# Layer norm's subtraction on GpSimd, its evacuation on DVE, and one-hot rows made eight at a time

**Trace summary.** One profiled execution on the slowest core, in us unless ns is written; L12 is line 12 of the kernel. 1 busy time (PEld: TensorE's weight loads), 2 busy tenths in 40 slices (PEclk: granted clock), 3 DMA queues, 4 the chain that ended last, 5 costly groups with the idle time before them and its releaser, 6 DMA issues.

```text
span 3921.7 us, 61953 instructions; the slowest of 8 cores (3846.0 to 3921.7 us)
## 1 busy us (share of the span) xinstructions
PE 3683.6 (94%) x22882; PEld 2192.4 (56%) x22882; DVE 1324.9 (34%) x1785; ACT 1918.7 (49%) x2583; POOL 552.9 (14%) x567
## 2 busy tenths in 40 slices
PE   4499999999999979999999999999998999999978
PEld 3344444444444435666666666666666666666633
DVE  6667777777777782000000000000000000000047
ACT  8578888888888865222222222222222222222234
POOL 0000000000000011121211212112121111112133
PEclk9999999999999999999999999999999999999989
DMA  8999999999999995173381172172634514511287
GB/s 226 176 114 111 120 114 114 115 117 112 113 112 114 109 143 168 39 180 63 60 215 46 38 210 44 28 210 44 155 88 65 181 36 70 183 29 39 80 272 266
DMA packets 264578, 462.66 MB, mean 118 GB/s; under 512 B 127905, under 2 KB 144289, under 8 KB 256034
## 3 DMA queue, kind: packets, MB, share of 16 engines
q0 software_dynamic: 133744, 336.35, 50.5%
q1 hardware_dynamic: 130546, 122.34, 13.1%
HBM read 1047.80 MB, written 190.32 MB: 316 GB/s over the span
## 4 chain that ended last, share of the span: by engine, by line
PE 79%; DMA 8%; DVE 7%; issue 4%; ACT 2%; POOL 0%; DVEq 0%; ACTq 0%; SPq 0%; POOLq 0%
PE psO L747 26%; PE psH L730 25%; PE psS L658 9%; PE psA L672 9%; DMA W2r<-w_scr,idxw 5%; PE psP L595 5%; DVE rec L1162 3%; PE psP L629 2%; PE psS L776 2%; DMA xt<-x 1%; ACT exp L859 1%; DVE Qbuf L1072 1%; DVE z_sb L1070 1%; DVE xl L920 1%; DMA cxT<-ctx_scr 1%
## 5 line engine op out<-in xcount | busy, mean ns | idle before, releaser
L872 ACT ACTIVATE hb<-psH,bt 128x256 bf16<-128x256 f32 x1248 | 583.3, 473 | 1637.8 <-PE psH L730 1629.2
L859 ACT ACTIVATE exp<-psS,cst 128x1024 bf16<-128x1024 f32 x1024 | 1118.6, 1113 | 172.0 <-PE psS L658 150.9
L747 PE MATMUL psO<-W2r,hb 128*128 128x512 bf16 x4992 | 1119.7, 383 | 36.7 <-DMA W2r<-w_scr,idxw 26.8
L730 PE MATMUL psH<-xsT,W1r 128*128 128x256 bf16 x9984 | 1116.1, 273 | 10.9 <-issue 10.9
L730 PEld LDWEIGHTS psH<-xsT,W1r 128*128 128x128 bf16 x9984 | 977.0, 98 | 157.4 <-issue 11.4
L747 PEld LDWEIGHTS psO<-W2r,hb 128*128 128x128 bf16 x4992 | 492.1, 99 | 607.1 <-issue 61.3
L1187 DVE TENSOR_TENSOR ysb<-psO,bt 128x1024 bf16<-128x1024 f32 x78 | 95.5, 1225 | 2132.0 <-PE psO L747 2132.0
L658 PE MATMUL psS<-Qbuf,Kbuf 128*128 128x512 bf16 x2048 | 612.3, 381 | 13.1 <-issue 5.2
L672 PE MATMUL psA<-exp,vaug 128*128 128x512 bf16 x2048 | 612.6, 381 | 0.4 <-ACT exp L859 0.4
L1162 DVE RECIPROCAL rec<-psA 64x256 f32<-64x256 f32 x256 | 437.5, 1734 | 79.4 <-PE psA L672 75.2
L672 PEld LDWEIGHTS psA<-exp,vaug 128*128 128x128 bf16 x2048 | 200.5, 98 | 245.5 <-issue 7.7
(11 more groups left out here) (136 smaller groups left out, 1603.8 us busy)
## 6 DMA issues: line engine op xcount, KB each, us to landing
w_scr<-w POOLq DMA_DIRECT2D x64, 2048.0 KB, 161.7
ys_scr<-ysb SPq DMA_DIRECT2D x39, 512.0 KB
xt<-x SPq DMA_DIRECT2D x32, 512.0 KB, 6.2
xo<-x SPq DMA_DIRECT2D x8, 2048.0 KB, 11.9
out<-ot SPq DMA_DIRECT2D x32, 512.0 KB
xn_scr<-xh SPq DMA_DIRECT2D x32, 256.0 KB, 7.1
ctx_scr<-ctx_buf SPq DMA_DIRECT2D x16, 512.0 KB, 12.5
cxT<-ctx_scr SPq DMA_DIRECT2D x8, 1024.0 KB, 9.8
```

What stands on the lines that cost most here:

```text
L730: mm = pe.matmul(psH[n % NPH][:, 0:BLK], W1r[c % 4][:, dt * 1024 + ft * 128: dt * 1024 + (ft + 1) * 128], xsT[k % 2][:, dt * BLK:(dt + 1) ...
L747: mm = pe.matmul(psO[rt][:, half * 512:(half + 1) * 512], hb[c % 3][:, ft * BLK + rt * 128: ft * BLK + (rt + 1) * 128], W2r[c % 4][:, ft * ...
L859: act.activation(exp_sb[n % 3][:], psS_[n % 2][:], AF.Exp, bias=cst[:, 1:2]).then_inc(a_exp, 1)
L872: act.activation(hb[c % 3][:, ft * BLK:(ft + 1) * BLK], psH[n % NPH][:, 0:BLK], AF.Relu, bias=bt[k % 2][:, f:f + 1]).then_inc(a_h, 1)
```

**Starting point.**

- time, median of 3: 3927.38 us (3926.79 to 4032.91)
- profiled execution, its time: 3923.19 us
- its span, slowest core (core 5): 3921.7 us
- spans of the eight cores: 3846.0 to 3921.7 us
- busy: TensorE, ScalarE, DVE, GpSimd: 94%, 49%, 34%, 14%
- DMA engines' share from 100 to 150 us (layer norm): 0.87
- DMA engines' share from 400 to 1480 us (attention): 0.99

**Computes.**

```python
xn = layernorm(x)                                  # x: 16 x 2048 x 1024, f32
q, k, vv = heads(xn @ Wq.T), heads(xn @ Wk.T), heads(xn @ Wv.T)     # 16 heads of 64
scores = q k^T + q R^T + u k^T + v R^T             # R: sin/cos of the relative position
s = softmax(scores) @ vv                           # 2048 x 2048 per head
s = s.reshape(...) @ Wo.T + bo
w, sel = top_k(xn @ Wg, 2); w = softmax(w)         # 8 experts
f = sum_k w_k * (relu(xn @ W1[sel_k] + b1) @ W2[sel_k] + b2)        # 1024 -> 4096 -> 1024
out = x + s * silu(f)
```

**Modification.** The subtraction goes to GpSimd's instruction stream, between its DMA issues; the four last ones stand behind the casts 0 to 3 of W1 and W2. The evacuation of the low part goes from ScalarE to DVE, one tile later than the high part's. The one-hot operands are made in 8 rounds of 8 instead of 16 rounds of 4, by 4 instructions with broadcast operands each; two rounds are in the last pair but one, the others are spread over the last pair, as are the rounds of `invert`.

```diff
+NHG = 2 * NTT // 8
+HOT_AT = ((NU - 2, 44), (NU - 2, 54), (NU - 1, 4), (NU - 1, 7), (NU - 1, 11), (NU - 1, 14), (NU - 1, 19), (NU - 1, 22))
+INV_AT = (2, 5, 9, 12, 16, 19, 24, 27)
...
         @block.gpsimd
-            gp.wait_ge(a_xnf, 4)
+            def lo_part(g):
+                gp.wait_ge(a_xnf, g + 1)
+                if g >= 2:
+                    gp.wait_ge(t_lo, g - 1)
+                gp.tensor_tensor(xl[g % 2][:], xnf[g % 2][:], xh[g % 3][:], ALU.subtract).then_inc(p_xl, 1)
+
+            for g in range(0, 4):
+                lo_part(g)
             (cast of Wk)
-            gp.wait_ge(a_xnf, 11)
+            for g in range(4, 11):
+                lo_part(g)
             (cast of Wq)
-            gp.wait_ge(a_xnf, 18)
+            for g in range(11, 18):
+                lo_part(g)
             (casts of half of Wv)
-            gp.wait_ge(a_xnf, NTT - 4)
+            for g in range(18, 28):
+                lo_part(g)
             gp.dma_start(out=wvbf_hbm, in_=wvT_d).then_inc(d_wvbf, 16)
             for n in range(NE * 4):
                 e, fq = n // 4, n % 4
+                if n == 4:
+                    for g in range(28, NTT):
+                        lo_part(g)
...
         @block.scalar
-            def lo_evac(g):
-                act.wait_ge(t_lo, g + 1)
-                if g >= 2:
-                    act.wait_ge(t_gate, g - 1)
-                act.activation(loT[g % 2][:], psL[g % 2], AF.Copy).then_inc(a_lo, 1)
...
         @block.vector
-            def lo_part(g): (subtraction, and the evacuation of tile g - 1's high part)
+            def hi_evac(g):
+                v.wait_ge(t_hi, g + 1)
+                v.tensor_copy(xnT3[:, :, g * 128:(g + 1) * 128],
+                              psX[g % 2].rearrange("p (dt t) -> p dt t", dt=NDT)).then_inc(v_hi, 1)
+
+            def lo_evac(g):
+                v.wait_ge(t_lo, g + 1)
+                if g >= 2:
+                    v.wait_ge(t_gate, g - 1)
+                v.tensor_copy(loT[g % 2][:], psL[g % 2]).then_inc(v_lo, 1)
...
                 if g >= 1:
-                    lo_part(g - 1)
+                    hi_evac(g - 1)
+                if g >= 2:
+                    lo_evac(g - 2)
...
             def one_hot(r):
-                if r >= 4:
-                    v.wait_ge(t_inv, r - 3)
-                for e in range(4 * r, 4 * r + 4):
-                    (three tensor_scalar: 128 x 128, 128 x 78, 128 x 78)
+                if r >= 2:
+                    v.wait_ge(t_inv, r - 1)
+                h3 = hot3[:, (r % 2) * 8:(r % 2) * 8 + 8, :]
+                es_ = slice(8 * r, 8 * r + 8)
+                g0 = (8 * r) % NTT
+                v.tensor_tensor(h3[:, :, 128 + NSL:HOT], iota[:, 0:NSL].unsqueeze(1).to_broadcast([128, 8, NSL]),
+                                slot[2][:, es_].unsqueeze(2).to_broadcast([128, 8, NSL]),
+                                ALU.is_equal).then_inc(v_eq, 1)
+                v.tensor_tensor(h3[:, :, 0:128], iota.ap().unsqueeze(1).to_broadcast([128, 8, 128]),
+                                slot[1][:, es_].unsqueeze(2).to_broadcast([128, 8, 128]), ALU.is_equal)
+                v.wait_ge(v_eq, 2 * r + 1)
+                v.tensor_tensor(h3[:, :, 128:128 + NSL], h3[:, :, 128 + NSL:HOT],
+                                rtab[:, C_TT + g0:C_TT + g0 + 8].unsqueeze(2).to_broadcast([128, 8, NSL]),
+                                ALU.mult).then_inc(v_eq, 1)
+                v.wait_ge(v_eq, 2 * r + 2)
+                v.tensor_scalar(h3[:, :, 128 + NSL:HOT], h3[:, :, 128 + NSL:HOT], rtab[:, C_IOB:C_IOB + 1], None,
+                                ALU.mult).then_inc(v_hot, 1)
...
-                if U == NU - 1 and r == 0:
+                if U == NU - 2 and r == 36:
                     step = decode(step)
-                if U == NU - 1 and r < 2 * NTT // 4:
-                    one_hot(r)
-                if U == NU - 1 and r == 2 * NTT // 4 + 1:
+                if (U, r) in HOT_AT:
+                    one_hot(HOT_AT.index((U, r)))
+                if U == NU - 1 and r == INV_AT[-1] + 2:
                     step = row_list(step)
```

More of the change, by code:

```diff
@@ L157, in build @@
         v_stat = sem("v_stat")
-        v_xl = sem("v_xl")
+        p_xl = sem("p_xl")
         v_dif = sem("v_dif")
@@ L168, in build @@
         v_hi = sem("v_hi")
-        a_lo = sem("a_lo")
+        v_lo = sem("v_lo")
         t_gate = sem("t_gate")
@@ L184, in build @@
         v_hot = sem("v_hot")
+        v_eq = sem("v_eq")
         t_inv = sem("t_inv")
@@ L544, in lo_transpose @@
             def lo_transpose(g):
-                pe.wait_ge(v_xl, g + 1)
+                pe.wait_ge(p_xl, g + 1)
                 if g >= 2:
-                    pe.wait_ge(a_lo, g - 1)
+                    pe.wait_ge(v_lo, g - 1)
                 for dt in range(NDT):
@@ L570, in _ @@
                               wg_hl[:, dt * 16:(dt + 1) * 16], start=(dt == 0), stop=False)
-                pe.wait_ge(a_lo, g + 1)
+                pe.wait_ge(v_lo, g + 1)
                 for dt in range(NDT):
@@ L677, in invert @@
                 pe.wait_ge(v_hot, r + 1)
-                for e in range(4 * r, 4 * r + 4):
+                for e in range(8 * r, 8 * r + 8):
                     o = (e % 16) * HOT
@@ L712, in _ @@
                     attend(n)
-                    if U == NU - 1 and r < 2 * NTT // 4:
-                        invert(r)
+                    if U == NU - 1 and r in INV_AT:
+                        invert(INV_AT.index(r))
                     while nxt is not None and spent < target(U + 1, r):
@@ L810, in _ @@
                     act.wait_ge(t_hi, g - 2)
-                    act.wait_ge(v_xl, g - 2)
+                    act.wait_ge(p_xl, g - 2)
                 act.activation(xh[g % 3][:], xt[g % 4][:], AF.Identity, bias=r[:, 2:3], scale=r[:, 1:2]).then_inc(a_xh, 1)
                 if g >= 2:
-                    act.wait_ge(v_xl, g - 1)
+                    act.wait_ge(p_xl, g - 1)
                 act.activation(xnf[g % 2][:], xt[g % 4][:], AF.Identity, bias=r[:, 2:3],
                                scale=r[:, 1:2]).then_inc(a_xnf, 1)
-                if g >= 1:
-                    lo_evac(g - 1)
-            lo_evac(NTT - 1)
             def evac_v0(jt, count):
@@ L910, in _ @@
             xnT3 = xnT.ap().rearrange("p (dt t) -> p dt t", dt=NDT)
-            def lo_part(g):
-                v.wait_ge(a_xnf, g + 1)
-                if g >= 2:
[L915 to L920, removed]
+            def hi_evac(g):
[4 more added lines that the diff above has]
+                v.wait_ge(t_lo, g + 1)
+                if g >= 2:
+                    v.wait_ge(t_gate, g - 1)
+                v.tensor_copy(loT[g % 2][:], psL[g % 2]).then_inc(v_lo, 1)
             for g in range(NTT):
@@ L937, in _ @@
                 if g >= 1:
-                    lo_part(g - 1)
[L939 to L942, removed]
+                    hi_evac(g - 1)
+                if g >= 2:
+                    lo_evac(g - 2)
+            hi_evac(NTT - 1)
+            lo_evac(NTT - 2)
+            lo_evac(NTT - 1)
             SH = [128, NTT, NE]
@@ L1112, in decode @@
                 return step + 3
+            hot3 = vaug[0][:, 0:16 * HOT].rearrange("p (e c) -> p e c", c=HOT)
             def one_hot(r):
@@ L1117, in one_hot @@
                     v.wait_ge(t_av, UPU * (NU - 2))
-                if r >= 4:
-                    v.wait_ge(t_inv, r - 3)
[L1120 to L1128, removed]
+                if r >= 2:
[15 more added lines that the diff above has]
+                                ALU.mult).then_inc(v_hot, 1)
             def row_list(step):
-                v.wait_ge(t_inv, 2 * NTT // 4)
+                v.wait_ge(t_inv, NHG)
                 v.tensor_copy(rowf[:], psP_[0][:, 0:2 * NSL]).then_inc(v_self, 1)
```

**Outcome.** The kernel now needs 0.54% less time.

The changed kernel takes 3906.88 us (median of 5, 3902.01 to 4245.6) against 3927.38 us (median of 5, 3921.01 to 4032.91): 0.9946 of the time before, 95% interval 0.9929 to 0.9964, some 21 us less. Ratios leave out the executions in which one die ran at a lower clock, the highest times of such a list. The profiled execution took 3902.01 us, with a span of 3900.1 us on its slowest core (core 3).

A forecast was written before the change was run, and what follows sets the result against it. Bounds: the layer norm's DVE, TensorE and ScalarE chain, broken by waits for x, and one-hot rows holding up TensorE's in-order stream in the last attention unit. Sum: 3927 - 3 (layer norm) - 22 (attention) = 3902 us; range 3880 to 3920 us.

The forecast's parts named there:

- The stages behind start that much earlier, and are TensorE's own.: Behind the attention: later stages start earlier by the whole gain and are bound by TensorE alone.
- The attention's 22 us: Last attention unit: batched one-hot rows let DVE keep up but for a small lag; gain 22 us.
- 30 us lost: Last attention unit: some 30 us of the 46 us for 16 exp steps lost, as TensorE waits for one-hot rows.
- 7 us that stay: Last attention unit: the 64 list matmuls stay and, crowded into 28 steps, cost some 7 us.
- 3.3 us was estimated: One-hot rows: a batched round of eight costs DVE about 1.2 + 3 x 0.7 = 3.3 us.
- The layer norm's 3 us: Layer norm: 8 us won over its tiles, 5 us given back; 3 us less.
- the 5 us taken off it: Layer norm: subtractions 28 to 31 queue behind nine GpSimd DMA issues, largely hidden under the x wait; 5 us given back.
- 0.5 us for each of some 15 tiles: Layer norm: tiles outside the stretches short of x may win 0.5 us each, 8 us.
- The way to the other side: Layer norm: GpSimd's subtraction takes about 6 us, 32 tiles lose 1.5 us each, kernel ends at 3953 us.

The follow-up runs named there:

- the one-hot part alone: The kernel before with only the batched, spread one-hot rows changed, layer norm as before; 1.0012 of the kernel before (0.9996 to 1.0028).
- the layer norm part alone: The kernel before with only the layer norm's subtraction and evacuation moved, one-hot rows as before; 0.9983 of the kernel before (0.9965 to 1.0001).
- one cast more: The changed kernel with an extra 2 MB cast, to a scratch nobody reads, behind the 64 weight casts; measured 1.0041 (1.0020 to 1.0061).

**Why the prediction was right in its sum, and where it failed.**

Forecast was 3902 us, in a range of 3880 to 3920 us, from 3 us less in the layer norm and 22 us less in the attention; measured was 3906.88 us, 0.9946 of the time before (0.9929 to 0.9964).

**The main cause.** DVE's one-hot rows had held TensorE's in-order stream up in the last head pair: 46 us for 16 steps that take 1.0 us each undisturbed. Eight rows at a time, begun in the pair before and spread out, they hold it up hardly at all: in the same 48 us, from 1412 to 1460 us, TensorE's matmuls were busy for 46.1 us at a granted clock of 1.00 (core 3), where they had been busy for 29.9 us at 0.82 (core 5 of the kernel before), and ahead of the list's matmuls TensorE waited 0.6 us for the rows on every core instead of 16 to 18 us. The attention fell from 1287.8 to 1265.6 us on the mean of the cores. How much of that is the cheaper instructions and how much the spreading, no run separates. Together with the layer norm it ended 31.2 us earlier. About half of that was lost again: the expert blocks started only 15.1 us earlier, as TensorE now waits 16.4 us ahead of them, where it waited 0.2 us. What bounds the wait is the end of the weight casts: from GpSimd's first gather, issued when all casts have landed, to the first expert matmul it took 49.6 us in the changed kernel, 50.4 us when it ran again, 49.9 us with the one-hot part alone, 50.3 us with the layer norm part alone and 50.3 us with one cast more. One cast more moved the expert blocks' start by 18.1 us, exactly as far as the casts' end, though the attention had ended 24.7 us earlier than in the kernel compared. On a chip where the casts end at 1481 us, the one-hot part alone shortened the attention as much and gained nothing (1.0012, 0.9996 to 1.0028).

**"The stages behind start that much earlier, and are TensorE's own."** This step failed. The expert blocks need three things, the attention's end, the weights and x, and only the first was looked at. The DMA share of 0.99 from 400 to 1480 us was in the table before, and GpSimd waits the casts out before it gathers. In the kernel before it made its first gather 58.4 us ahead of the expert blocks, where 49.6 us are enough: a second path with 8.8 us of slack. The attention's end moved by 31.2 us, the casts' end by 6.3 us, and 31.2 - 6.3 - 8.8 = 16.1 us is the wait that came. A third path lies close behind: with 4 of the 64 casts left out, the gather of x waited for the row list, which was ready 38.5 us after the last pair's first score, and the wait fell from 21.5 to 7.7 us on the mean, not to nothing.

**The attention's 22 us.** Right in mechanism and in size: 22.2 us in the first pair of traces. The two terms behind it, 30 us lost and 7 us that stay, come out as 32 and 9 us: in the two kernels without 4 casts, where a gather marks the last pair's first score, that pair took 96.3 us before the change and 73.5 us after it, 22.8 us less, where 64 steps of 1.0 us would take 64 us. A round costs DVE 0.80 + 1.22 + 0.80 + 0.38 = 3.2 us, where 3.3 us was estimated.

**The layer norm's 3 us.** Too small; the step that failed is the 5 us taken off it. The last transpose came 8.1 us earlier in the first pair of traces; with the layer norm changed it lies at 168.1 to 172.9 us in six traces (means of eight cores), without the change at 176.4 to 177.8 us in four. The forecast was 0.5 us for each of some 15 tiles; a tile then took 4.1 to 4.3 us instead of 4.46 us, 0.2 to 0.4 us less, and the casts began some 4 us earlier. The 5 us to be given back, because four subtractions queue behind nine DMA issues, were not: the issues took 6.5 us, and the subtraction behind the first two still waited 18 us for ScalarE, which waited for a store of `xh` that took 35 us beside the casts. Whether the gain comes from the moved subtraction or from the moved evacuation, no run separates.

**The way to the other side**, a subtraction of 6 us on GpSimd: it takes 2.12 us, against DVE's 1.22 us, with hardly any spread beside DVE's evacuations (2.11 us at least, 2.12 us in the median, 3.12 us at most). The Trainium skill, "Trainium Architecture — The Big Picture", section "The five engines, in one table", calls streaming elementwise work on GpSimd 2 times slower than on DVE; the trace is near it, 1.7 times. The Trainium skill, "SBUF — State Buffer", section "Who interferes with whom", says that a DVE instruction that reads at most one operand from SBUF, outside its two-port modes, doesn't contend with GpSimd. The evacuations, which read PSUM, agree so far as the steady 2.12 us shows.

**Why the sum fitted.** By luck: two errors cancelled. Up to the first score 9 us were won where 3 were forecast, and 16 us of the 31 were lost ahead of the expert blocks. That accounts for 15 us of gain; the other 5 or so of the 21 us lie within the scatter of the expert blocks on the odd cores, which end last (2201 to 2245 us from core to core and trace to trace). What remains open: why, with 4 of the 64 casts left out, the DMA transposes of x took 55 and 54 us on two cores and 27 to 31 us on the six others; and why the kernel before the change was 0.55% slower without these casts, which no trace here explains.

**What to carry to other kernels.**

When a stage is shortened, ask what else the next stage waits for, and when that arrives: a wait of 0.2 us behind the stage says that its end was the last of several, not by how much. The slack is found on the other paths, here casts that end 58 us ahead of a join for which 50 us are needed from there. Behind the second path there may be a third. And where one chip's casts end 15 us later than another's (1481 against 1467 us), a change measured on one may be worth nothing on the next; compare all kernels on one chip, and stages on all cores.

**What the runs showed of the hardware.**

- The rate of the casts differs from chip to chip: from their second issue to GpSimd's first gather the kernel's 64 casts took 1338 to 1343 us on chip B and 1325 to 1330 us on chip C, and 1320 to 1323 us in the first measurement. The attention showed no such difference (1262 to 1268 us with the one-hot part changed).
- The first four DMA transposes of x, SBUF to SBUF, took 26 to 30 us on 55 of 56 cores of the seven kernels in which all casts were made and x was gathered behind W1 (43 us on the other), and 51 to 72 us where x was gathered first and they ran beside six gathers of 2 MB; moving a small transfer ahead of large ones didn't bring its consumer forward. With 60 casts they took 26 to 31 us on six cores and 49 to 55 us on cores 1 and 7.
- A wide compare with broadcast operands takes DVE 1.22 us for 1024 bf16 elements and 0.80 us for 624; the `tensor_scalar` on the same 624 elements takes 0.38 us.
